# Row of s2 by transposing a column of the h tiles, and a shifted schedule of preparation, in a graph attention kernel

### Which function is being tuned?

```python
# first layer: graph attention
h = jnp.einsum('bnc,cf->bnf', x, W)
a1, a2 = (a[:F_, 0], a[F_:, 0])
s1 = jnp.einsum('bnf,f->bn', h, a1)
s2 = jnp.einsum('bnf,f->bn', h, a2)
e = jax.nn.leaky_relu(s1[:, :, None] + s2[:, None, :], negative_slope=ALPHA)
e = e * mask[None, :, :]                      # mask = adj
att = jax.nn.softmax(e, axis=2)
h_prime = jnp.einsum('bij,bjf->bif', att, h)
# jax.nn.elu(h_prime + beta * h)
x = _layernorm(x + attention(x), axis=-1)
# second layer: three gated steps on x with adj and five weights
x = _layernorm(x + gated(x, adj), axis=-1)
```

### What does the change do?

For batches 1 to 7 the row of s2 is no longer a product with W a2. The h tiles are formed first, VectorE copies both extra columns of each (s1 and s2) into `s12`, and TensorE transposes the s2 column, repeated over 128 columns, tile by tile into the bank (four transposes per half row). Batch 0 keeps the products. The uses of a later batch are then in the order x, h, row, and are shifted: the four x uses of batch b+2 and its first two h tiles follow steps 5 to 7 of batch b, the other six h tiles of batch b+1 follow steps 0 to 2 of batch b, the row follows step 3. The four x uses of batch 1 stand before the first step of batch 0, and its eight h tiles follow steps 0 to 2 of batch 0 (three, three, two).

```diff
--- before.py
+++ after.py
@@ -105,7 +105,7 @@
     beta_col = own("beta_col", [P, 1])
     minus_half = own("minus_half", [P, GROUP])
     table_scrap = own("table_scrap", [P, GROUP])
-    s1 = [own(f"s1_{u}", [P, NT]) for u in range(2)]
+    s12 = [own(f"s12_{u}", [P, NT, 2]) for u in range(2)]
     row_max = own("row_max", [P, 2, NT])
     neg_max = own("neg_max", [P, 2, NT])
     row_sum = own("row_sum", [P, 2, NT])
@@ -226,9 +226,34 @@
 
         return FIRST_BANKS[r][:, :] if b == 0 and r < XT else prep_bank[r % 2]
 
-    def lo_count(r):
-
+    def row_half(b, r):
+
+        first = XT if b == 0 else XT + NT
+        return r - first if first <= r < first + ROW else None
+
+    def h_tile(b, r):
+
+        return r - XT - ROW if b == 0 else r - XT
+
+    def lo_count(b, r):
+
+        if b:
+            return min(r + 1, LOS)
         return r + 1 if r < XT else XT if r < XT + ROW else r + 1 - ROW
+
+    def uses_at(b, it):
+
+        if it < 3:
+            uses = [(b + 1, XT + 2 + 2 * it + n) for n in range(2)]
+            if b == 0:
+                uses = [(1, XT + use) for use in ((0, 1, 2), (3, 4, 5), (6, 7))[it]]
+        elif it == 3:
+            uses = [(b + 1, XT + NT + n) for n in range(ROW)]
+        elif it > 4:
+            uses = [(b + 2, 2 * (it - 5) + n) for n in range(2)]
+        else:
+            uses = []
+        return [(of, r) for of, r in uses if of < BATCHES]
 
     def sync(sp):
         sp.dma_start(W_ext[:, :, 0:FEAT], W.rearrange("(k p) f -> p k f", p=P)).then_inc(weights_loaded, 16)
@@ -321,7 +346,7 @@
             if r >= XT or b:
 
                 pe.wait_ge(prep_hi, USES * b + r - 1)
-                lo = lo_count(r - 2) if r >= 2 else r - 1
+                lo = lo_count(b, r - 2) if r >= 2 else r - 1 if b == 1 else 0
                 pe.wait_ge(prep_lo, LOS * b + lo)
             if r < XT:
                 half, k = divmod(r, KC)
@@ -335,17 +360,29 @@
                                                x_in[:, half * PER_BANK + t, k * P:(k + 1) * P], ident[:, :])
                 last.then_inc(prep_ready, 1)
                 return
-            if XT <= r < XT + ROW:
-
-                pe.wait_ge(prep_hi, USES * b + KC * (r - XT + 1))
-                pe.wait_ge(prep_lo, LOS * b + KC * (r - XT + 1))
-            if r < XT + ROW:
-                cols = slice((r - XT) * HALF, (r - XT + 1) * HALF)
+            row = row_half(b, r)
+            if row is not None and b:
+
+                pe.wait_ge(prep_lo, LOS * b + XT + PER_BANK * (row + 1))
+                for n in range(PER_BANK):
+                    t = row * PER_BANK + n
+                    last = nc.tensor.transpose(out[:, n * P:(n + 1) * P], s12[u][:, t, 1:2].to_broadcast([P, P]), ident[:, :])
+                last.then_inc(prep_ready, 1)
+                return
+            if row is not None:
+
+                pe.wait_ge(prep_hi, USES * b + KC * (row + 1))
+                pe.wait_ge(prep_lo, LOS * b + KC * (row + 1))
+                cols = slice(row * HALF, (row + 1) * HALF)
                 prods = split_products([(wa2_hi[:, k, :], wa2_lo[:, k, :], xT_hi[:, k, cols], xT_lo[:, k, cols])
                                         for k in range(KC)])
                 dst = out[:, :]
             else:
-                cols = slice((r - XT - ROW) * P, (r - XT - ROW + 1) * P)
+                t = h_tile(b, r)
+                if b:
+                    pe.wait_ge(prep_hi, USES * b + KC * (t // PER_BANK + 1))
+                    pe.wait_ge(prep_lo, LOS * b + KC * (t // PER_BANK + 1))
+                cols = slice(t * P, (t + 1) * P)
                 prods = split_products([(xT_hi[:, k, cols], xT_lo[:, k, cols], W_hi[:, k, :], W_lo[:, k, :])
                                         for k in range(KC)])
                 dst = out[:, 0:EXT]
@@ -434,9 +471,8 @@
                     nc.tensor.transpose(prep_bank[REST_USE % 2][0:1, 0:P], rest_bits[:, NT:NT + 1], ident[:, :]).then_inc(rest_turned, 1)
                 mix(b, u, it, following)
                 ahead(b, u, it, 2, following, turn_probs)
-                if following and it < USES // 2:
-                    prep(b + 1, 1 - u, 2 * it)
-                    prep(b + 1, 1 - u, 2 * it + 1)
+                for of, r in uses_at(b, it):
+                    prep(of, of % 2, r)
                 if not following:
                     for v, what in turned_in(it):
                         turn_operand(v, what)
@@ -457,6 +493,8 @@
         prep(0, 0, 12)
         turn_probs(0, 0, 1)
         prep(0, 0, 13)
+        for r in range(XT):
+            prep(1, 1, r)
         for b in range(BATCHES):
             steps(b, b % 2, range(NT), b < BATCHES - 1)
 
@@ -468,22 +506,21 @@
             if r < XT:
                 half, k = divmod(r, KC)
                 nc.scalar.activation(xT_hi[:, k, half * HALF:(half + 1) * HALF], src[:, :], ACT.Copy).then_inc(prep_hi, 1)
-            elif r < XT + ROW:
-                half = r - XT
-                nc.scalar.activation(s2_row[u][:, half * HALF:(half + 1) * HALF], src[:, :], ACT.Copy).then_inc(prep_hi, 1)
+            elif row_half(b, r) is not None:
+                row = row_half(b, r)
+                nc.scalar.activation(s2_row[u][:, row * HALF:(row + 1) * HALF], src[:, :], ACT.Copy).then_inc(prep_hi, 1)
             else:
-                t = r - XT - ROW
-                nc.scalar.activation(h_hi[u][:, t, :], src[:, 0:FEAT], ACT.Copy).then_inc(prep_hi, 1)
+                nc.scalar.activation(h_hi[u][:, h_tile(b, r), :], src[:, 0:FEAT], ACT.Copy).then_inc(prep_hi, 1)
 
         def score(b, u, it):
 
-            act.wait_ge(prep_hi, USES * b + XT + ROW)
+            act.wait_ge(prep_hi, USES * b + XT + ROW + (NT if b else 0))
             act.wait_ge(prep_lo, LOS * b + XT + it + 1)
             if started(b, it):
 
                 act.wait_ge(probs_ready, NT * b + it - 1)
             nc.scalar.activation(logits[it % 2][:, :], s2_row[u][:, :], ACT.Identity,
-                                 bias=s1[u][:, it:it + 1]).then_inc(logits_ready, 1)
+                                 bias=s12[u][:, it, 0:1]).then_inc(logits_ready, 1)
 
         def exponentials(b, u, it):
             act.wait_ge(neg_max_ready, NT * b + it + 1)
@@ -575,14 +611,18 @@
         prep(0, 0, 13)
         score(0, 0, 3)
         high_probs(0, 0, 1)
+        prep(1, 1, 0)
+        prep(1, 1, 1)
         exponentials(0, 0, 2)
+        prep(1, 1, 2)
+        prep(1, 1, 3)
         for b in range(BATCHES):
             steps(b, b % 2, range(NT), b < BATCHES - 1)
 
     def vector(dve):
         def prep(b, u, r):
 
-            if XT <= r < XT + ROW:
+            if row_half(b, r) is not None:
                 return
             src = prep_out(b, r)
             dve.wait_ge(prep_hi, USES * b + r + 1)
@@ -591,8 +631,8 @@
                 cols = slice(half * HALF, (half + 1) * HALF)
                 nc.vector.tensor_tensor(xT_lo[:, k, cols], src[:, :], f32(xT_hi[:, k, cols]), ALU.subtract).then_inc(prep_lo, 1)
             else:
-                t = r - XT - ROW
-                nc.vector.tensor_copy(s1[u][:, t:t + 1], src[:, FEAT:FEAT + 1])
+                t = h_tile(b, r)
+                nc.vector.tensor_copy(s12[u][:, t, :], src[:, FEAT:EXT])
                 nc.vector.tensor_tensor(h_lo[u][:, t, :], src[:, 0:FEAT], f32(h_hi[u][:, t, :]), ALU.subtract).then_inc(prep_lo, 1)
 
         def low_probs(b, u, it):
@@ -758,9 +798,8 @@
                     for v, what in turned_in(it - 1):
                         if isinstance(what, int):
                             gate_lo(v, what)
-                if following and 1 <= it <= USES // 2:
-                    prep(b + 1, 1 - u, 2 * it - 2)
-                    prep(b + 1, 1 - u, 2 * it - 1)
+                for of, r in uses_at(b, it - 1) if it else uses_at(b - 1, NT - 1) if b else []:
+                    prep(of, of % 2, r)
                 if (b, it) in EARLY:
 
                     stage, of, part = EARLY[b, it]
```

### What did one profiled run look like?

The page is one execution under the profiler, slowest core; times in us unless marked ns, Lnnn a source line. Parts: engine busy times, 40 slices in busy tenths (PEclk is TensorE's granted clock), DMA queues, the critical chain, the costliest instruction groups (busy, mean ns, idle before and its releaser), DMA issues.

```text
span 1444.3 us, 19589 instructions
## 1 busy us (share of the span) xinstructions
PE 1402.5 (97%) x7273; PEld 1178.0 (82%) x7273; DVE 1047.5 (73%) x2087; ACT 715.2 (50%) x1124; POOL 46.5 (3%) x45
## 2 busy tenths in 40 slices
PE   7999999999899999999999999999999999999995
PEld 7998899999787777778777778777778777778774
DVE  4799998899637776667776667786667776544666
ACT  4988677877543444433444443343444333443322
POOL 0000000000000000000000000000000000000000
PEclk9999999999999999999999999999999999999998
DMA  6022111111233223333423232433224252001222
GB/s 218 30 88 74 59 60 59 60 45 59 93 83 88 58 67 74 98 105 96 125 58 75 72 109 61 144 95 81 71 76 117 59 146 59 14 17 30 59 56 62
DMA packets 110271, 111.94 MB, mean 78 GB/s; under 512 B 35936, under 2 KB 98144, under 8 KB 108256
## 3 DMA queue, kind: packets, MB, share of 16 engines
q1 hardware_dynamic: 109248, 109.88, 26.9%
q10 hardware_dynamic: 928, 0.79, 0.3%
HBM read 55.06 MB, written 31.46 MB: 60 GB/s over the span
## 4 chain that ended last, share of the span: by engine, by line
PE 86%; DVE 9%; issue 2%; ACT 2%; POOL 0%; POOLq 0%; DVEq 0%; ACTq 0%
PE upper L1140 28%; PE lower L1122 25%; PE lower L1140 18%; PE upper L396 7%; PE upper L353 3%; PE lower L363 2%; DVE logits L615 2%; DVE logits L609 2%; DVE pT_lo L603 1%; ACT logits L485 1%; PE lower L447 1%; PE lower L374 1%; ACT pT_hi L501 0%; PE upper L334 0%; DVE adjT_hi L592 0%
## 5 line engine op out<-in xcount | busy, mean ns | idle before, releaser
L1122 PE MATMUL lower<-adjT_hi,state_hi 128*128 128x512 f32 x768 | 302.8, 394 | 1.7 <-issue 1.7
L1122 PE MATMUL lower<-adjT_hi,state_lo 128*128 128x512 f32 x768 | 302.6, 394 | 0.0
L1415 DVE SCALAR_TENSOR_TENSOR reset<-reset,adj_rows 128x512 f32<-128x512 f32 x96 | 66.4, 691 | 168.7 <-ACT reset L1277 168.7
L1122 PEld LDWEIGHTS lower<-adjT_hi,state_hi 128*128 128x128 f32 x768 | 143.7, 187 | 37.5 <-issue 2.0
L1122 PEld LDWEIGHTS lower<-adjT_hi,state_lo 128*128 128x128 f32 x768 | 143.7, 187 | 35.4
L1241 ACT ACTIVATE aT_hi<-lower 128x512 fp32r<-128x512 f32 x96 | 57.2, 596 | 210.5 <-PE lower L1122 210.5
L1140 PE MATMUL upper<-aT_lo,gate_hi 128*128 128x512 f32 x384 | 151.8, 395 | 0.0
L1140 PE MATMUL upper<-aT_hi,gate_hi 128*128 128x512 f32 x384 | 151.7, 395 | 0.0
L1140 PE MATMUL upper<-aT_hi,gate_lo 128*128 128x512 f32 x384 | 151.7, 395 | 0.0
L1296 ACT ACTIVATE cand<-lower,bias 128x512 f32<-128x512 f32 x96 | 66.1, 688 | 137.8 <-DVE adj_rows L1434 103.6
L1267 ACT ACTIVATE adj_rows<-upper,bias 128x512 f32<-128x512 f32 x96 | 66.1, 688 | 133.2 <-PE upper L1140 130.3
(11 more groups left out here) (147 smaller groups left out, 3190.6 us busy)
## 6 DMA issues: line engine op xcount, KB each, us to landing
state_rows<-late_rows SPq DMA_DIRECT2D x256, 64.0 KB, 2.0
state_rows<-x_rows SPq DMA_DIRECT2D x8, 1024.0 KB, 7.0
adj_rows<-x_turned_rows SPq DMA_DIRECT2D x64, 128.0 KB, 3.4
x_in<-in_x_dram SPq DMA_DIRECT2D x7, 1024.0 KB, 5.6
x_rows<-x_rows SPq DMA_DIRECT2D x7, 1024.0 KB, 6.0
adj_rows<-late_rows SPq DMA_DIRECT2D x112, 64.0 KB, 2.0
out_dram<-x_rows SPq DMA_DIRECT2D x7, 1024.0 KB, 4.4
mixed_rows<-mixed SPq DMA_DIRECT2D x12, 512.0 KB, 2.6
```

The lines of the kernel that those rows point to most:

```text
L1122: last = nc.tensor.matmul(lower[q][:, :], w, m, start=(i == 0), stop=(i == len(prods) - 1))
L1415: nc.vector.scalar_tensor_tensor(out=reset[:, o, :], in0=reset[:, o, :], scalar=1.0, in1=hT[s][:, o, half(c)], op0=ALU.add, op1=ALU.mult). ...
```

### How long did it take before?

| | |
|---|---|
| time, median of 3 runs | 1447.65 us (1446.12 to 1447.82) |
| profiled execution: time | 1446.13 us |
| profiled execution: span | 1444.3 us |
| TensorE (PE) busy | 1402.5 us, 97% of the span |
| VectorE (DVE) busy | 1047.5 us, 73% |
| ScalarE (ACT) busy | 715.2 us, 50% |
| chain that ended last | PE 86%, DVE 9%, issue 2%, ACT 2% |

### What did the forecast say?

TensorE's instruction stream was taken to bound the middle of the attention phase, with VectorE close behind. The terms 8.2 + 1 - 1.5 - 1.5 gave a gain of about 6.2 us: 1441.4 us, range 1435 to 1446 us.

### Did it help?

Run time stayed within half a per cent, up by 0.26%.

| | before | after |
|---|---|---|
| time, median | 1446.88 us (1445.86 to 1449.35, 8 runs) | 1451.51 us (1449.52 to 1452.70, 8 runs) |
| ratio after/before | | 1.0026, 95% interval 1.0016 to 1.0035 |
| profiled execution: time, span | 1446.13, 1444.3 us | 1452.70, 1450.9 us |
| PE busy | 1402.5 us | 1397.2 us |
| DVE busy | 1047.5 us | 1049.4 us |

The account below looks back on a forecast made before the run.

Parts of the forecast that it names:

- The row's cost on TensorE: Row of s2, batches 1 to 7: eight transposes replace twelve products, 2.05 us less per batch, 14.4 us at most.
- 80% of that is realised in the five middle batches: Attention phase, middle batches: 80% of TensorE's saving on the row was expected to shorten the kernel, 8.2 us.
- TensorE's and VectorE's steps are nearly equal: Middle of the attention phase: TensorE's step takes 5.35 us, VectorE has 5.10 us of work without a gap.
- VectorE decides from 132 to 180 us: Attention phase, 132 to 180 us: VectorE sets the pace, as TensorE is idle there for 5.3 us.
- The start costs 1.5 us: Before the first mixing step: four uses of x now lie there, charged as a loss of 1.5 us.
- the three-tile steps of batch 0: Batch 0, steps with three h tiles: the third use waits for VectorE to read the first, charged 1.5 us.
- a chain through ScalarE and VectorE with only two banks: Start: the four uses of x run through both engines and two banks; the reason for the 1.5 us charge.
- Batches 0 and 1 gain 1 us: First two batches of the attention phase: together they were expected to save 1 us.
- The strongest way to the other side: VectorE sets the pace nearly everywhere, bank waits at start and in batch 0 cost 6 us: near 1450 us; slower 0.07.

### Why was the prediction wrong?

The main cause of the measured outcome: the order that the transposed row needs costs more than the transposes save. With the new order and the old row of products the kernel took 1461.87 us (1.0096 of before) and its attention phase 12.5 us more; with the transposes on top the phase gets 9.0 us of that back. Left over is a loss of 3.5 us in the attention phase, beside a measured ratio of 1.0026, 3.8 us.

The forecast was a gain of 6.2 us, and the range ended at 1446 us. Point by point:

- *The row's cost on TensorE falls from 2.87 to 0.8 us.* Right: eight transposes of a column repeated 128 times last 0.79 us, as long as eight transposes of x tiles.
- *80% of that is realised in the five middle batches (2 to 6), 8.2 us.* This step failed most. Batches 2 to 5 got 0.15 to 0.23 us each and batch 6 got 2.2, 3.0 us in all, and of the 2.2 us a part is preparation that moved from batch 6 to batch 0. The prediction read that TensorE's and VectorE's steps are nearly equal, 5.35 and 5.10 us, and turned it into a percentage. It didn't walk the next batch's row through the queues. The row comes after step 3 in the new order, and the logits need it at step 4. ScalarE therefore copies it just ahead of the logits, VectorE's leaky ReLU waits 1.15 us for them, the low part of tile 5 of the probabilities stands behind it, and TensorE, which has no preparation in step 4, waits 1.51 us for this. Another 0.49 us comes two tiles later. With the leaky ReLU of step 4 moved behind the low part alone, batches 3 to 5 fell from 41.7 to 40.7 us each and the kernel to 1447.27 us, no slower than before. They are then 1.2 us shorter than before, of the 2.1 us that the transposes save. That VectorE's amount of work was the limit in these batches is excluded by this run, as it removed no work. Batch 2 is another case: the prediction itself had read that VectorE decides from 132 to 180 us, which is most of it, and yet counted it among the five. There VectorE does decide: with one of its low parts taken away, batch 2 became 1.15 us shorter in the kernel before and 1.05 us in the changed one.
- *The start costs 1.5 us and the three-tile steps of batch 0 another 1.5.* Mis-sized: start and batch 0 together cost 5.9 us. The four x uses in front, put alone into the kernel before, cost 3.0 us (1451.10 us measured, ratio 1.0022). The mechanism was half right. The prediction named a chain through ScalarE and VectorE with only two banks. The chain is there, the banks don't matter: with four of them the changed kernel took 1451.03 us, the same as with two. What holds the start are the two queues, in which the high and low parts of the four uses stand ahead of the next probabilities. VectorE gets to these 13.7 us behind its copy of the fourth h tile with two banks, 13.8 us with four and 9.7 us before. This is read from the traces; no run took these copies out of the queues. The other 2.9 us of the start and batch 0 come with the new places of the h tiles and of batch 2's uses. About 1.8 of them I estimate to be preparation of batch 2 that TensorE does earlier, net of the shorter row. In the trace the third use of a step waits 1.3 us in two places, for ScalarE's h_hi; how the rest splits was not tried.
- *Batches 0 and 1 gain 1 us.* Wrong in sign: even batch 1 alone takes 0.55 us more. The transposes are worth 1.0 us there, and the new order costs 1.55 us.
- The strongest way to the other side was told as VectorE's pace in the middle and waits of 6 us at the start, ending near 1450 us. That is close to the measured 1451.51 us, with 5.9 us in the start and batch 0, but slower had a chance of 0.07. Its reason is only in part the right one: in batches 3 to 5 it is not VectorE's pace but one wait in its queue. The term that made it likely, the new order's own price in the middle batches (1.1 us each, by the run with the old row), was missing from the sum.

### What carries over to other kernels?

When work is cut from the busiest engine and the order of work changes with it, cost the two apart: first the new order with the old work, by walking the chain from each moved result through every in-order queue up to the next instruction of the busiest engine. A step from which the busiest engine's side work has been moved away (here step 4, left with mixing and transposing alone) is where its neighbours' latencies show as waits. In an in-order queue, an instruction that waits for something not urgent should stand behind the one that the busiest engine needs next: here moving one instruction by two places was worth 1 us in each of batches 3 to 5 and 4 us in all, and nothing in batch 2, where VectorE's work is the limit.

### What did the runs show of the hardware?

- A stationary operand that is one column repeated over 128 columns costs TensorE no more than an ordinary tile. In the changed kernel, from 194 to 360 us, where the granted clock is 1.00, the weight loads of the row's transposes average 137 ns and those of the x tiles 141 ns, and eight transposes of either kind take 0.79 to 0.80 us up to the next product.
- Within the attention phase batches repeat closely in different executions and kernels: batch 7, untouched, took 35.56 to 35.58 us in all eight traces, and batches 3 and 5 of one kernel agree within 0.03 us. So differences of a few tenths of a microsecond can be read from such stretches, though not from the total.
- What scatters the total by about 3 us lies elsewhere, in two places. The instructions ahead of the first difference ended either at 29.95 us or at 31.45 to 31.71 us. And at the first products of the gated phase the granted clock was 0.50, the lower of its two levels, in four of the eight traces and 1.00, the upper one, in the other four; from the last reading of a mixed tile to the end these took 1055.1 to 1056.3 us and 1053.5 to 1053.7 us. The idle time ahead doesn't tell which it will be: the changed kernel had waits of 0.78 and 1.74 us there with two banks and got 0.50, and 0.87 and 1.72 us with four and got 1.00.
- The clock can fall inside a stretch that one wants to compare. The kernel before with tile 5's low part on ScalarE has the same instructions as before up to batch 2, yet its start took 17.90 instead of 16.39 us: behind a wait of 1.81 us the granted clock was 0.50 from 40 to 42 us, and three products of the first mixing took 0.64 us there instead of 0.35; the kernel before had a wait of 1.80 us there and kept 1.00. 0.36 us of the difference was there already ahead of it (the end of that wait, measured from the copy), so I estimate that the starts compared above, which all have 1.00 from 36 us on, are good to 0.4 us.
